# Fourth layer of a graph network: ten tiles summed from gathered rows, fifteen by matrix product

## The edit

The ten tiles of lowest degree, groups 0 and 1, are no longer computed from the dense matrix. For each of their edge slots POOL gathers 128 rows of x from DRAM, with the indices that the third layer used, into a ring of four quads; VectorE multiplies each with the edge weights of the slot and adds it to a sum in PSUM. Unused slots point to a row of zeros. TensorE transposes the finished sums in place of a product, and the rest of the layer is as before. The groups run in the order 2, 3, 0, 4, 1, where 2, 3 and 4 are products. The loads of x move from POOL's queue to ScalarE's. The output product of a group now goes to one PSUM range, and VectorE adds the bias to a whole group at once. The plan, made early in the kernel, also counts the quads and rings of the ten tiles, and their weights are copied to a table.

```diff
+LT = 2 * GT
+LOWS = LT * K
...
+                s(nc.vector.tensor_copy(low_quads, quads_f[:, 0:LT]))
+                for n, last in enumerate((NT, GT, LT)):
+                    s(nc.vector.tensor_scalar(tmp_i[:, n:n + 1], upto_q[:, last - 1:last], 3.0, None, ALU.add))
...
+                s(nc.vector.tensor_copy(low_rings[:, 0:1], tmp_i[:, 1:2]))
+                s(nc.vector.tensor_tensor(low_rings[:, 1:2], tmp_i[:, 2:3], tmp_i[:, 1:2], ALU.subtract))
...
+                        if t < LT:
+                            s(nc.vector.tensor_copy(low_w[:, ds(at_quad, K)], tab_edge[:, t, :, 1].bitcast(F32)))
...
-        def load_blocks(sp, ring, landed, used_sem):
+        def load_blocks(sp, ring, landed, used_sem, first, groups):
 
 
             by_group = dense[0:NP * NP, :].rearrange("(g i s p n) two -> g s p i (n two)", g=NG, i=GT, s=NT, p=P)
-            with sp.Fori(0, NG) as g:
+            with sp.Fori(0, groups) as g:
                 with sp.Fori(0, NT // WR) as q:
                     for j in range(WR):
                         hold(sp, used_sem, g * NT + q * WR + (j + 1))
                         sp.dma_start(ring[:, j, :, :].rearrange("p (i n) two -> p i (n two)", i=GT),
-                                     by_group[ds(g, 1), ds(q * WR + j, 1), :, :, :].rearrange("a b p i n -> (a b p) i n")
+                                     by_group[ds(g + first, 1), ds(q * WR + j, 1), :, :, :].rearrange("a b p i n -> (a b p) i n")
                                      ).then_inc(landed[j], 16)
             for j in range(WR):
-                sp.wait_ge(landed[j], 16 * NT)
+                sp.wait_ge(landed[j], 16 * groups * (NT // WR))
...
+        low_acc = psb6("low_acc", [P, LT, D])
+        low_stage = psb6("low_stage", [P, 2, BLOCK], I32)
+        QUADS = 4
+        low_rows = big_a[:, 0:QUADS * 4 * D].rearrange("p (r d) -> p r d", d=D)
...
+        order = [2, 3, 0, 4, 1]
+        dense_of = {s: n for n, s in enumerate(s for s, g in enumerate(order) if g >= 2)}
+        out6 = flat[:, 4 * 512:4 * 512 + GW].rearrange("p (t d) -> p t d", t=GT)
+        MAX_Q = LOWS // 4
 
         with nc.Block() as block:
             @block.sync
             def _(sp):
                 sp.sem_inc(block_used6, WR)
-                load_blocks(sp, wt6, block6_in, block_used6)
+                load_blocks(sp, wt6, block6_in, block_used6, 2, NG - 2)
 
             @block.tensor
             def _(pe):
...
+                for s, g in enumerate(order):
+                    if s > 0:
+                        pe.wait_ge(st_ready, s * 4)
+                    if s in dense_of:
+                        n = dense_of[s]
+                        for b in range(NT):
+                            if b % GT == 0:
+                                pe.wait_ge(x3_in[b // GT], 16)
+                            pe.wait_ge(block6_in[b % WR], n * (16 * NT // WR) + 16 * (b // WR + 1))
+                            for k in range(2):
+                                for h in range(2):
+                                    last = nc.tensor.matmul(banks[:, 2 * k + h, 0:HGT], big_b[:, b * D + k * P:b * D + (k + 1) * P],
+                                                            wt6[:, b % WR, h * HGT:(h + 1) * HGT, 0],
+                                                            start=b == 0, stop=b == NT - 1)
+                            last.then_inc(block_used6, 1)
+                    else:
+                        pe.wait_ge(low_ready, (g + 1) * GT)
+                        for k in range(2):
+                            for i in range(GT):
+                                last = nc.tensor.transpose(flat[:, k * 1024 + i * P:k * 1024 + (i + 1) * P],
+                                                           low_acc[:, g * GT + i, k * P:(k + 1) * P], ident[:, :])
+                        last.then_inc(low_psum, 1)
+                    if s == 0:
+                        pe.wait_ge(w_in6, 32)
+                    pe.wait_ge(st_ready, s * 4 + 4)
+                    if s > 0:
+                        pe.wait_ge(y6_ready, s)
+                    for i in range(GT):
+                        for k in range(2):
+                            last = nc.tensor.matmul(out6[:, i, :], st[:, k, i * P:(i + 1) * P], w6[:, k, :],
+                                                    start=k == 0, stop=k == 1)
+                    last.then_inc(out6_psum, 1)
+            @block.scalar
+            def _(act):
+                for n in range(NG):
+                    act.dma_start(big_b[:, n * GW:(n + 1) * GW].rearrange("p (t d) -> p t d", t=GT),
+                                  x3_dram[n * GTP:(n + 1) * GTP, :].rearrange("(t p) d -> p t d", p=P)).then_inc(x3_in[n], 16)
+                act.dma_start(w6[:, :, :], L3_W.rearrange("(k p) m -> p k m", p=P)).then_inc(w_in6, 16)
+                act.dma_start(b6[:, :], L3_b.to_broadcast([P, D])).then_inc(w_in6, 16)
+                for s, g in enumerate(order):
+                    if s > 0:
+                        act.wait_ge(out6_psum, s)
+                    if s in dense_of:
+                        act.wait_ge(block_used6, dense_of[s] * NT + (NT + WR))
                         for k in range(2):
                             for h in range(2):
...
+                                nc.scalar.activation(st[:, k, h * HGT:(h + 1) * HGT], banks[:, 2 * k + h, 0:HGT], ACT.Copy
+                                                     ).then_inc(st_ready, 1)
+                    else:
+                        act.wait_ge(low_psum, g + 1)
                         for k in range(2):
...
+                            nc.scalar.activation(st[:, k, :], flat[:, k * 1024:k * 1024 + GTP], ACT.Copy).then_inc(st_ready, 2)
+                    deviation(act, s, var6, dev6)
 
             @block.vector
             def _(dve):
...
+                quad_reg = dve.alloc_register("low_quad")
+                dve.reg_mov(quad_reg, 0)
+                counts = [dve.value_load(low_quads[0:1, t:t + 1], min_val=1, max_val=K // 4) for t in range(LT)]
+                dve.sem_inc(acc_done, 4 * QUADS)
+                def low_tile(t):
+                    acc = banks[:, 7, (t % 2) * D:(t % 2 + 1) * D]
+                    if t >= 2:
+                        dve.wait_ge(low_ready, t - 1)
+                    nc.vector.memset(acc, 0.0).then_inc(acc_clear, 1)
+                    dve.wait_ge(acc_clear, t + 1)
+                    with dve.Fori(0, counts[t]):
+                        q = dve.snap(quad_reg, min_val=0, max_val=MAX_Q - 1)
+                        hold(dve, low_landed, q + 2)
+                        for u in range(4):
+                            at = dve.snap((q % QUADS) * 4 + u, min_val=0, max_val=4 * QUADS - 1)
+                            unit = dve.snap(q * 4 + u, min_val=0, max_val=LOWS - 1)
+                            hold(dve, acc_done, q * 4 + (4 * QUADS + u))
+                            nc.vector.scalar_tensor_tensor(acc, low_rows[:, ds(at, 1), :].rearrange("p o d -> p (o d)"),
+                                                           low_w[:, ds(unit, 1)], acc, ALU.mult, ALU.add).then_inc(acc_done, 1)
+                        dve.reg_add(quad_reg, quad_reg, 1)
+                    hold(dve, acc_done, dve.snap(quad_reg, min_val=1, max_val=MAX_Q) * 4 + 4 * QUADS)
+                    nc.vector.tensor_copy(low_acc[:, t, :], acc).then_inc(low_ready, 1)
+                def finish(s):
+                    g = order[s]
+                    steps = Steps(dve, step6, s * STEP6)
+                    if s == 0:
+                        dve.wait_ge(w_in6, 32)
+                    if s > 0:
+                        dve.wait_ge(x4_ready, s * GT)
+                    dve.wait_ge(out6_psum, s + 1)
+                    nc.vector.tensor_tensor(y6[:, :, :], out6, b6[:, None, :].to_broadcast([P, GT, D]), ALU.add
+                                            ).then_inc(y6_ready, 1)
+                    dve.wait_ge(y6_ready, s + 1)
+                    steps(nc.vector.scalar_tensor_tensor(y6[:, :, :].rearrange("p t d -> p (t d)"),
+                                                         y6[:, :, :].rearrange("p t d -> p (t d)"), 0.0,
+                                                         big_c[:, g * GW:(g + 1) * GW], ALU.max, ALU.add))
+                    layer_norm(dve, steps, lambda i: y6[:, i, :], lambda i: big_d[:, g * GW + i * D:g * GW + (i + 1) * D],
+                               lambda i, ins: ins.then_inc(x4_ready, 1), s, var6, dev6)
+                    assert steps.n == STEP6, steps.n
+                for t in range(4):
+                    low_tile(t)
+                finish(0)
+                for t in range(4, 7):
+                    low_tile(t)
+                finish(1)
+                low_tile(7)
+                finish(2)
+                low_tile(8)
+                low_tile(9)
+                finish(3)
+                finish(4)
 
             @block.gpsimd
             def _(pool):
...
```

(40 more changed lines are left out.)

## The program it belongs to

```python
def _L3_gnn_ref(X, edge_src, edge_dst, edge_vals, W, b):
    msgs = edge_vals[:, None] * X[edge_src]
    H = jax.ops.segment_sum(msgs, edge_dst, num_segments=3125)
    H = jnp.dot(H, W) + b
    return jax.nn.relu(H)
...
x = _layernorm(x + _L0_gnn_ref(...), axis=-1)    # weighted sum of neighbours, two dense layers
x = _layernorm(x + _L1_gnn_ref(...), axis=-1)    # graph convolution
x = _layernorm(x + _L2_gnn_ref(...), axis=-1)    # mean, max, min and deviation over neighbours
x = _layernorm(x + _L3_gnn_ref(x, src, dst, edge_weight, L3_W, L3_b), axis=-1)
```

## The kernel as it stood

| what | value |
|---|---|
| median of three runs | 2624.5 us (2620.42 to 2634.95) |
| profiled execution: own time, span | 2623.96 us, 2622.2 us |
| TensorE (PE) busy | 1877.3 us, 72% |
| VectorE (DVE) busy | 1445.1 us, 55% |
| POOL busy | 1210.8 us, 46% |
| ScalarE (ACT) busy | 537.6 us, 21% |
| granted TensorE clock, mean | 0.939 |

### Its profile

How to read it: one execution, slowest core, us unless ns; L and a number is a source line. 1 busy time by engine, 2 the same in 40 slices (tenths; PEclk the granted TensorE clock), 3 DMA queues, 4 the chain that set the end, 5 groups by cost and what they waited for, 6 DMA issues and landing times. The chain is left out here.

```text
span 2622.2 us, 40761 instructions
## 1 busy us (share of the span) xinstructions
PE 1877.3 (72%) x9488; PEld 1399.3 (53%) x9488; DVE 1445.1 (55%) x2454; ACT 537.6 (21%) x898; POOL 1210.8 (46%) x1333
## 2 busy tenths in 40 slices
PE   4000000899975548768997499999999999599997
PEld 4000000666653337635554478788888888366664
DVE  7768888777753323202322598888888786111111
ACT  0500000222211112201111234334444444000000
POOL 5374878767667710040001575555666666100000
PEclk9999999999997769879998799999999999799998
DMA  5888720677743240099993432222222233388884
GB/s 208 350 292 297 266 63 1 181 217 215 216 125 120 81 120 20 30 306 319 312 318 116 119 105 71 81 79 84 81 86 85 87 90 96 124 273 274 264 268 161
DMA packets 312597, 432.75 MB, mean 165 GB/s; under 512 B 33177, under 2 KB 284261, under 8 KB 305746
## 3 DMA queue, kind: packets, MB, share of 16 engines
q1 hardware_dynamic: 265618, 346.00, 40.2%
q0 software_dynamic: 46912, 85.94, 11.3%
HBM read 334.90 MB, written 97.01 MB: 165 GB/s over the span
## 5 line engine op out<-in xcount | busy, mean ns | idle before, releaser
L194 POOL DMA_INDIRECT big_a<-p_dram,pna_stage x480 | 456.2, 951 | 281.5 <-DVE banks L1455 150.8
L197 POOL DMA_INDIRECT dense<-dense_stage x456 | 477.1, 1046 | 175.4 <-issue 151.8
L613 PE MATMUL banks<-turned_w,xg 128*128 128x320 f32 x1000 | 302.7, 447 | 141.2 <-DVEq L785 122.3
L601 PE MATMUL banks<-ident,wt 128*128 128x128 f32 x625 | 98.6, 297 | 306.7 <-DMA wt<-dense 304.9
L1624 PE MATMUL banks<-wt,big_b 128*128 128x320 f32 x1000 | 285.2, 446 | 26.1 <-DMA big_b<-x_dram 22.5
L613 PEld LDWEIGHTS banks<-turned_w,xg 128*128 128x128 f32 x1000 | 184.9, 197 | 221.5 <-issue 168.7
L601 PEld LDWEIGHTS banks<-ident,wt 128*128 128x128 f32 x625 | 93.7, 206 | 326.6 <-issue 312.6
L797 DVE TENSOR_TENSOR big_b<-big_b,banks 128x640 f32<-128x640 f32 x250 | 205.3, 821 | 102.1 <-PE banks L613 64.3
L1624 PEld LDWEIGHTS banks<-wt,big_b 128*128 128x128 f32 x1000 | 189.2, 190 | 121.1 <-issue 31.3
L1497 ACT ACTIVATE m<-z 128x512 f32 x238 | 148.0, 630 | 330.3 <-PE banks L1554 270.7
L1533 PE MATMUL banks<-wpost,aggt 128*128 128x512 f32 x400 | 205.4, 595 | 0.0
(11 more groups left out here) (276 smaller groups left out, 2705.1 us busy)
## 6 DMA issues: line engine op xcount, KB each, us to landing
wt<-dense SPq DMA_DIRECT2D x375, 640.0 KB, 5.4
dense<-zeros SPq DMA_DIRECT2D x50, 1600.0 KB
big_a<-p_dram,pna_stage POOLq DMA_INDIRECT x480
dense<-dense_stage POOLq DMA_INDIRECT x456
big_b<-in_xT SPq DMA_DIRECT2D x1, 3200.0 KB, 13.8
big_c<-in_x SPq DMA_DIRECT2D x1, 3200.0 KB, 15.2
x_dram<-x1g SPq DMA_DIRECT2D x5, 640.0 KB, 3.3
big_b<-x_dram POOLq DMA_DIRECT2D x5, 640.0 KB, 6.9
```

Of the source, the lines that this page charges most:

```text
L194: return nc.gpsimd.indirect_dma_start(to, None, table, IndirectOffsetOnAxis(ap=index, axis=0))
L197: return nc.gpsimd.indirect_dma_start(table, IndirectOffsetOnAxis(ap=index, axis=0), rows, None, **how)
L601: last = nc.tensor.transpose(flat[:, (q % 2) * 1024 + i * P:(q % 2) * 1024 + (i + 1) * P], wt[:, q, i, :, 0], ident[:, :])
L613: last = nc.tensor.matmul(banks[:, 4 + 2 * h + half, 0:HGT], xg[:, h * P:(h + 1) * P], turned_w[:, q, half * HGT:(half + 1) * HGT], start= ...
```

## Forecast, written ahead of the run

The prediction took TensorE to bound the fourth layer, with DMA not far behind at 0.84. It summed 2624.5 - 99 (products saved) + 27 (products waiting for DMA) + 3 (plan) to about 2556 us, 8 times in 10 between 2526 and 2594.

## Measured

New time over old: 0.9732, so faster.

| | time |
|---|---|
| before, median of four runs | 2624.66 us (2620.42 to 2634.95) |
| changed, median of four runs | 2552.82 us (2551.26 to 2560.15) |
| ratio | 0.9732, 95% interval 0.9704 to 0.9759 |
| profiled execution of the changed kernel: own time, span | 2551.26 us, 2549.6 us |

The page's slices of the changed kernel, now about 63.7 us each; the products and sums of the fourth layer begin at 2277.6 us and fill a little more than the last four, where they filled a little more than the last five.

The account below looks back on a forecast made before the run.

Parts of the forecast that it names:

- The products saved, 129 us less 15 us for each summed group, 99 us: Fourth layer, TensorE: two of five groups' products go, 129 us; each returns as transposes, evictions and output product, 15 us; saving 99.
- The gathers and their pace: Fourth layer, POOL: 160 gathers, 148 carrying terms, 1.35 us each from 2273 us; last sum by about 2500 us.
- the bad case of 2.2 us a gather: Fourth layer: loaded DMA makes POOL wait for each quad's landing; last sum at 2605 us, end at 2640 us.
- The products that wait for DMA, 27 us: Fourth layer: products running beside the gathers wait for blocks, some 15% over 190 us, about 27 us.
- sum of shares, 0.29 and 0.84: Fourth layer, DMA engines: gathers' share 0.29 plus the existing 0.84 makes 1.13, so products wait for blocks.
- The end, "17 us remain as before": End of the fourth layer: after the last output product 17 us remain, as before the change.
- The handoff of a summed group, 15 us: Fourth layer: each summed group's transposes, two evictions and 6.29 us output product, with handoffs, estimated at 15 us.
- The plan, 3 us: Plan made early in the kernel: some small added operations cost 3 us, an estimate.
- The strongest way to the other side: Fourth layer: POOL waits for each quad's landing, 2.2 us a gather, end at 2640 us; slower overall was given 0.04.

## Review

### Why the forecast of 2556 us came out so near

The kernel went from 2624.66 to 2552.82 us, and the main cause is that TensorE no longer makes the matrix products of two of five groups, on the path that sets the end. This is shown by leaving things out: with all five groups as products and everything else of the change the kernel took 2616.4 us; with the two groups' products left out, and neither gathers nor additions in their place, 2514.0 us; with gathers and additions, 2552.8 us (the kernel before took 2624.7 us beside this last one and 2621.1 us beside the other two). So the products are worth 102 us, the gathers give some 38 us back, and the rest of the change brings about 6 us (0.23%, interval 0.08% to 0.39%). Point by point:

**The products saved, 129 us less 15 us for each summed group, 99 us: right.** From the first product to the end the layer took 332.7 us with five products and 237.2 us with three and two empty sums, 95.5 us less; the rest of the 102 us lies ahead of the first product, where starts scatter. The two summed groups cost 14.6 and 13.9 us there.

**The gathers and their pace: right.** Expected were 160, with 148 terms, 1.35 us each, and the last sum at about 2500 us. There were 161 with 148 terms, and the last sum stood at 2497.9 us. POOL issued 160 of them from 2273.5 to 2504.9 us; less 6.5 us for five stores between them that is 1.41 us each. It issues one every 1.25 us when nothing holds it, and waited now and then for a landing or for VectorE. The forecast counted all 160 gathers for its 2500 us, but only the 148 terms for the 2605 us that it gave as the bad case of 2.2 us a gather.

**The products that wait for DMA, 27 us: right in kind and nearly in size.** The three products were 14.9, 3.6 and 4.9 us longer than without gathers, 23.4 us. (The forecast's own sum of shares, 0.29 and 0.84, is 13% too much for the DMA engines, which gives 25 us over its 190 us; it took "some 15%".) When the same gathers read 32 instead of 256 numbers of a row, the second and third were back at 62.2 us, as without gathers, and the first was 3.8 us longer. It was not spread evenly, as the forecast had it: two thirds fell on the first product, whose blocks came together with the loads of x and of the weights and the first gathers. The Trainium skill, "DMA: Bandwidth & Descriptors", section "Queues, rings and completion order", says that a DMA engine takes turns between the queues that have work for it, packet by packet. The landing times fit this: a block landed after 5.4 us in the layer before, after 9.9 us beside the gathers, and after 5.7 us when these read 128 bytes a row.

**The end, "17 us remain as before": this step failed.** From the last output product to the end it took 23.5 us. In all three kernels that gather in this layer it was 23.5 us or more, and 10.1 us passed between the last store's instruction and the end; in the two without gathers it was 17.3 us, and 3.9 to 4.0 us passed. The 6 us lie in one instruction, the DRAIN with which POOL closes the layer. First the changed kernel, then the one without gathers and additions (durations in ns, minimum, median and maximum):

```profile
L1630 POOLq DRAIN  x1: 8217/8217/8217, 2541.1 to 2541.1; - x1
```

```profile
L1630 POOLq DRAIN  x1: 2092/2092/2092, 2513.1 to 2513.1; - x1
```

It took 8.22 us in all three kernels that gather here, with 128 bytes a row too, so it does not go by the bytes. In the kernel before it took 2.67 us here, but 8.64 us at the end of the third layer, where POOL gathers as well, so that trace already showed the price. What POOL does in that time, and what sets its length, stays open: in an earlier part of the same kernel, with about as many indirect DMAs as in the third layer, it took 1.11 us.

**The handoff of a summed group, 15 us: 19.3 us for the first, 14.4 us for the second.** TensorE had turned the five sums of the first group and then stood for 11.47 us, where it stood for 5.85 us without gathers:

```profile
2420.97 4.58 PE L1669 MATMUL banks<-w,st 128*128 128x256 f32 x20 [1.57 <-ACT st L1688]
2425.40 1.25 PE L1658 MATMUL banks<-ident,low_acc 128*128 128x128 f32 x10
2438.12 6.71 PE L1669 MATMUL banks<-w,st 128*128 128x256 f32 x20 [11.47 <-ACT st L1693]
```

The sums of that group had long been there. ScalarE takes its work in order, and ahead of the eviction stood the standard deviation of the group before, a step of its layer norm; that waited for VectorE's layer norm, which stood behind the additions of the seventh tile, which waited for their gathers. When those additions were moved behind the layer norm, and the eviction ahead of the deviation, TensorE's wait fell to 1.47 us; without gathers, but with the eviction still behind the deviation, it was 5.85 us. But the kernel took 2570.6 us, as POOL's gathers then stood still for up to 15.6 us and its stores came late.

**The plan, 3 us: not seen.** The first product began at 2277.63 us, and at 2277.97 us before; as that start lay up to 13 us apart in six profiled kernels, 3 us can't be told here. What can be told is a cost of the same size that the forecast did not have: ahead of its first product TensorE stood 22.5 us before, until the first rows of x had landed, and 24.2 to 26.0 us in the five kernels that load x from ScalarE's queue, until a block of the dense matrix had, 1.6 to 3.4 us longer.

**What the forecast left out.** With all five groups as products and the rest of the change in place, the layer took 11.5 us less than before by the profiles (6 us by the timed runs). About 4.9 us of it are TensorE's clock: before, the granted clock was 0.50 (1.2 GHz) for 3.4 us in each of the last three output products, behind a wait of 2.1 us for ScalarE, and they took up to 6.29 us, against 4.66 us for the first two at 1.00; with five products and the rest of the change the wait was 1.57 us, the clock stayed at 1.00, and each took 4.58 us. 3.8 us lie in the first product's stretch, and most of what is left is the shorter wait. The 11.5 us are as large as two costs that the forecast left out as well, 6.2 us at the end and 5.2 us in the handoffs beside the gathers. The account by stretches of the layer is -95.5 (two products less, two summed groups more) + 23.4 (products that wait) + 5.2 (handoffs) + 6.2 (end) - 11.5 (rest of the change) = -72.2 us, against the forecast's -99 + 27 + 3 = -69 us. The large terms were right; that the sum was off by 3 us only is the luck of small ones that cancel.

**The strongest way to the other side,** gathers of 2.2 us each held up by the loaded DMA, did not come: a gather landed after 5.9 us, and with up to eight on their way, as POOL's code allows, that does not hold POOL up for long. But the change stood nearer to another limit than the forecast knew, POOL's own queue, as its timeline shows (start, duration, idle time before and what ended it):

```profile
2504.00 0.94 POOL L198 DMA_INDIRECT big_a<-x_dram,low_stage  x1 [0.30 <-DMA big_a<-x_dram,low_stage]
2507.64 1.02 POOL L201 DMA_INDIRECT out<-big_d,node_of_rank  x1 [2.70 <-issue]
...
2533.30 1.03 POOL L201 DMA_INDIRECT out<-big_d,node_of_rank  x1 [5.80 <-DVE big_d L189]
...
2538.50 0.98 POOL L201 DMA_INDIRECT out<-big_d,node_of_rank  x1 [0.31 <-issue]
```

The gathers ended at 2504.9 us, and then fifteen stores went out one behind the other until 2527.5 us. The last five waited 5.80 us for data. Gathers that ended 6 us later would have set the end, as they did when the additions were moved.

### What to carry to other kernels

Work moved to an idle engine is not free when it brings bytes to a DMA that is already at 0.84: price it as the bytes' share of the stretch, and look for the place where the start-up loads coincide, as most of the loss fell there. Read the time after the last product from a stage that does what the new one will do: POOL's closing instruction took 8 us behind gathers and 2 to 3 us without. Then list, for each engine that takes its work in order, what stands between a result and its reader: a small operation of one group ahead of another's eviction cost more than the transposes did. Before reordering to remove such a wait, see what the engine that you make wait was feeding: a ring of four quads held out for less than the 16 us for which VectorE stood.

### What the runs showed of the hardware

POOL's time for an indirect gather of 128 rows does not depend on the bytes: 960 ns at 1 KB a row in the changed kernel, and 962 ns when the same gathers read 128 bytes a row:

```profile
L198 POOL DMA_INDIRECT big_a<-x_dram,low_stage x161 | 154.9, 962 | 56.3 <-issue 37.0 <-DMA big_a<-x_dram,low_stage 9.5 <-DVE banks L1717 5.2
```

The Trainium skill, "Perfetto Trace Analysis", section "DMA Instruction — SWDGE (GPSIMD)", says that the end of such an instruction in a profile is that of making its descriptors, not of moving the data. These two numbers agree.

After its 11.47 us without work TensorE's output product took 6.71 us, against 4.58 us for the one 17 us earlier; the granted clock was 0.72 on average in those 20 us, a mixture of 1.2 and 2.4 GHz. Without gathers, after a wait of 5.85 us, it took 7.61 us, and after a wait of 1.47 us, with the eviction put ahead of the deviation, 4.58 us. So this cost goes with the wait in the handoff of a summed group and not with the gathers.

With gathers the DMA engines carried 343 to 348 GB/s at a share above 1, and when the gathers read 128 bytes a row 271 to 293 GB/s, without a wait of TensorE. The Trainium skill, "DMA: Bandwidth & Descriptors", section "Specifications", gives about 358 GB/s as a core's limit to its memory. The trace does not bear this out as a ceiling: from 64 to 127 us, where zeros are written to DRAM, the same execution moved 377 GB/s on average. What held the product windows at 343 to 348 GB/s is not shown.
